# A decoder block's gated feed-forward part: up products formed twice on chip instead of stored raw and read back

## The diff under test

Only 4 of the 16 groups of up products (SPILLED) are stored raw. For the other 12, VectorE takes the maximum straight from PSUM in the up stage and the values are dropped; in the product-maximum stage TensorE forms them again from the stored parts of h, and ScalarE rounds them from PSUM. The rounded 16-bit up values of 12 groups are stored for the down stage, which loads these; those of the last four stay in SBUF. PSUM is used in pairs of banks, so a copy or a maximum takes 128x1024 at once. The parts of h have four buffers instead of two. In 13 of 32 pieces ScalarE rounds the sigmoid in place of VectorE. The product maximum is two passes over a whole group (128x3072, with an 8-bit throw-away output); the passes over absolute values are gone. The up scale is formed before the last requantised product. In the gate stage the load of h for three groups on is issued ahead of the stores of a group's raw gate values.

```diff
+SPILLED = 4
+        F_ORDER = [4, 0, 5, 6, 7, 1, 8, 9, 10, 2, 11, 12, 13, 3, 14, 15]
+        REDONE = [g for g in F_ORDER if g >= SPILLED]
+        KEPT_U = F_ORDER[-4:]
+        def pair_bank(k):
+            return psum[:, 2 * (k % 4):2 * (k % 4) + 2, :].rearrange("p a k -> p (a k)")
+        def products(pe, q, n, half, waits):
+            for c in range(3):
+                if waits is not None:
+                    waits(c)
+                for a in range(2):
+                    m = 2 * c + a
...
+                last.then_inc(s_raw, 1)
 # gate stage, SyncE
-                        if g + 2 < NG:
-                            load_h(g + 2)
                         store_x(g)
-                        for j in (2 * g, 2 * g + 1):
-                            if j >= KEPT:
-                                store_raw(False, j)
+                        if g + 3 < NG:
+                            load_h(g + 3)
+                        if g >= NG // 2:
+                            store_raw(g, 0)
+                            store_raw(g, 1)
 # up stage, ScalarE
-                        more = i < NG
+                        more = i < SPILLED
                         if more:
-                            copy(True, 2 * i, range(0, 2))
+                            copy(NG + i, 0)
                         gate(j)
...
+                        round_sigmoid(j + 1)
 # up stage, VectorE
+                    def up_maximum(i, c):
+                        q = NG + i
+                        if i < SPILLED:
+                            dve.wait_ge(s_copy, 3 * q + c + 1)
+                            src = raw_group(q)[:, c * PAIR:(c + 1) * PAIR]
+                        else:
+                            dve.wait_ge(s_raw, 3 * q + c + 1)
+                            src = pair_bank(3 * q + c)
+                        dve.tensor_reduce(out=up_max[:, 3 * i + c:3 * i + c + 1], in_=src, axis=AX.X, op=ALU.max,
+                                          apply_absolute_value=True).then_inc(s_umax, 1)
 # product-maximum stage
+                @block.tensor
+                def _(pe):
+                    for q in range(2 * NG, 2 * NG + len(REDONE)):
+                        pe.wait_ge(s_xld[q % XBUFS], 16 * ((q - NG) // XBUFS + 1))
+                        products(pe, q, q % XBUFS, 0, lambda c: free_of(pe, 3 * q + c - 4))
...
+                            q = 2 * NG + REDONE.index(g)
+                            for c in range(3):
+                                act.wait_ge(s_raw, 3 * q + c + 1)
+                                act.activation(f_u16(n)[:, c * PAIR:(c + 1) * PAIR], pair_bank(3 * q + c), ACT.Copy,
+                                               scale=st(C_U)).then_inc(s_u16, 1)
...
-                        if j in BY_ABS:
-                            largest(j, 0, p_abs[:, n % 2, :], u_abs[:, n % 2, :]).then_inc(s_omax, 1)
-                        else:
-                            largest(j, 0, p16[:, j, :], f_u16(j)).then_inc(s_omax, 1)
-                            largest(j, 1, p16[:, j, :], f_u16(j)).then_inc(s_omax, 1)
+                        for way in range(2):
+                            dve.tensor_tensor_reduce(out=o_all[:, k % 3, :], in0=keep[:, g * W2:(g + 1) * W2],
+                                                     in1=f_u16(n), scale=(1.0, -1.0)[way], scalar=0.0,
+                                                     op0=ALU.mult, op1=ALU.max,
+                                                     accum_out=o_max[:, way, n:n + 1]).then_inc(s_omax, 1)
 # down stage
-                                act.activation(u_d16[:, j % 2, :], u_raw[:, j % 2, :], ACT.Copy,
-                                               scale=st(C_U)).then_inc(s_du16, 1)
+                            sp.dma_start(u_d16[:, n % 2, :], u16_d[D_ORDER[n]]).then_inc(s_dul[n % 2], 16)
```

More of the change, by code:

```diff
@@ L152, in sem @@
             return top.enter_context(nc.semaphore(name))
-        banks = [top.enter_context(nc.psum_tensor(f"bank{n}", [P, 512], F32)) for n in range(8)]
+        psum = top.enter_context(nc.psum_tensor("banks", [P, 8, 512], F32))
+        banks = [psum[:, n, :] for n in range(8)]
         ident = sb("ident", [P, P])
@@ new lines, in decoder_kernel, with free_of @@
+        s_raw = sem("raw_pair_done")
+        s_copy = sem("raw_pair_copied")
+        s_umax = sem("up_pair_maximum_ready")
+        s_xld = [sem(f"x_parts_loaded_{n}") for n in range(XBUFS)]
+        s_gl = [sem(f"slot_loaded_{n}") for n in range(2)]
+        s_u16 = sem("f_up16_ready")
+        def free_of(eng, k):
+            q = k // 3
+            if q < NG + SPILLED:
+                eng.wait_ge(s_copy, k + 1)
+            elif q < 2 * NG:
+                eng.wait_ge(s_umax, 3 * SPILLED + k - 3 * (NG + SPILLED) + 1)
+            else:
+                eng.wait_ge(s_u16, u16_steps(F_ORDER.index(REDONE[q - 2 * NG]), k % 3))
@@ new lines, in u16_steps, with x_part @@
+        def u16_steps(n, c):
+            return sum(2 if g < SPILLED else 3 for g in F_ORDER[:n]) + c + 1
+        def x_part(n, hl, c):
+            return x_hl[:, n, hl, :].rearrange("p (b c t) -> p b c t", b=GB, c=NC)[:, :, c, :]
+        def products(pe, q, n, half, waits):
[4 more added lines that the diff above has]
+                    m = 2 * c + a
+                    bank = psum[:, 2 * ((3 * q + c) % 4) + a, :]
+                    cols = slice(half * FF + m * P, half * FF + (m + 1) * P)
+                    for k in range(NC):
+                        hi, lo = x_part(n, 0, k), x_part(n, 1, k)
+                        pe.matmul(bank, w_gu_t[:, k, 0, cols], hi, start=k == 0, stop=False)
+                        pe.matmul(bank, w_gu_t[:, k, 0, cols], lo, start=False, stop=False)
+                        last = pe.matmul(bank, w_gu_t[:, k, 1, cols], hi, start=False, stop=k == NC - 1)
+                last.then_inc(s_raw, 1)
@@ L1094, in decoder_kernel @@
             s_xl = sem("x_lo_ready")
[L1095 to L1100, removed]
+            s_xst = [sem(f"x_parts_stored_{n}") for n in range(XBUFS)]
+            s_rmax = sem("gate_piece_maxima_ready")
+            s_store = [sem(f"raw_stored_{n}") for n in range(2)]
             s_tg = sem("top_gate_steps")
             s_flag = sem("gate_pass_flag_ready")
-            s_gl = [sem(f"gate_loaded_{n}") for n in range(2)]
             s_g16 = sem("gate16_ready")
             s_sig = sem("sigmoid_ready")
-            s_s16 = sem("sigmoid16_ready")
+            s_s16 = sem("sigmoid16_by_vector_ready")
+            s_s16a = sem("sigmoid16_by_scalar_ready")
             s_p16 = sem("product16_ready")
@@ L1113, in decoder_kernel, with raw_group, slot_uses, by_scalar @@
             s_pm = sem("gate_pass_maximum_ready")
-            def staged(up, j):
-                return (PIECES - KEPT if up else -KEPT) + j
-            def gate_src(j):
-                return kept_raw[:, j, :] if j < KEPT else slot_in[:, j % 2, :]
+            def raw_group(q):
+                if q < NG // 2:
+                    return kept_raw[:, q * W2:(q + 1) * W2]
+                return stage[:, q % 2, :]
+            def slot_uses(q):
+                return (q - NG // 2) // 2
+            def gate_src(j):
+                return kept_raw[:, j * W:(j + 1) * W] if j < KEPT else slot_in[:, j % 2, :]
+            def by_scalar(j):
+                return j % 2 == 1 and j // 2 + 1 >= SPILLED
+            def rounded_by(j, scalar):
+                return sum(by_scalar(a) == scalar for a in range(j + 1))
             def when_needed(eng):
@@ L1182, in _ @@
                         sp.wait_ge(s_pg, PIECES)
[L1183 to L1193, removed]
+                    for i in range(NG):
+                        for h in range(2):
+                            if i < SPILLED:
+                                store_raw(NG + i, h)
+                            if KEPT <= 2 * i + h:
+                                load_gate(2 * i + h)
+                        if NG + XBUFS + i < 2 * NG + XBUFS:
+                            load_x(NG + XBUFS + i)
@@ L1195, in _ @@
+                    for n in range(2):
+                        sp.wait_ge(s_store[n], 32 * (NG // 4 + SPILLED // 2))
+                    sp.wait_ge(s_g16, PIECES)
+                    for n in range(2):
+                        sp.dma_start(slot_in[:, n, :], up_d[2 * F_ORDER[1] + n]).then_inc(s_gl[n], 16)
                 @block.tensor
                 def _(pe):
[L1197 to L1209, removed]
@@ L1211, in _ @@
                     for r in range(4):
                         pe.wait_ge(s_xl, r + 1)
-                        products(r, r, 1)
-                    with pe.Fori(1, NG // 4, 1) as q:
+                        products(pe, r, r, 1, lambda c: free_of(pe, 3 * r + c - 4) if 3 * r + c >= 4 else None)
+                    with pe.Fori(1, NG // 4, 1) as p:
                         for r in range(4):
-                            pe.wait_ge(s_xl, q * 4 + (r + 1))
-                            products(q * 4 + r, r, 1)
```

(175 more changed lines are left out.)

248 lines of the change are left out of this document (109 added, 139 removed).

## The program it belongs to

```python
def act_qdq(x):                       # 16-bit, one scale for the whole tensor
    qmax = 2.0 ** (ACT_BITS - 1) - 1.0
    scale = jnp.maximum(jnp.max(jnp.abs(x)) / qmax, 1e-12)
    return jnp.clip(jnp.round(x / scale), -qmax - 1.0, qmax) * scale

x = act_qdq(x)                                        # 8192 x 256
up = act_qdq(x @ lpbq_dequant(w_up).T)                # 8192 x 768
gate = act_qdq(x @ lpbq_dequant(w_gate).T)            # 8192 x 768
sig = fixed_qdq_u16(jax.nn.sigmoid(gate))
gate = act_qdq(gate * sig)
o = act_qdq(gate * up)
return o @ lpbq_dequant(w_down).T
```

## The kernel as it stood

| what | value |
|---|---|
| median of three runs | 1882.37 us (1880.41 to 1884.53) |
| profiled execution, own time | 1882.14 us |
| span of the profiled execution | 1880.3 us |
| busy in the span: TensorE, VectorE, ScalarE, GpSimd | 1494.6, 1606.0, 1290.9, 917.7 us |
| data moved by DMA | 279.17 MB |
| first maximum of a gate piece starts | 1299.7 us |
| gate maximum reduced (gate stage ends) | 1437.3 us |
| up maximum reduced (up stage ends) | 1623.4 us |
| first and last product maximum start | 1631.3 and 1730.8 us |
| end of the span (down stage ends) | 1880.3 us |

### One profiled run, no edit

The page is one execution under the profiler, slowest core; times in us unless marked ns, Lnnn a source line. Parts: engine busy times, 40 slices in busy tenths (PEclk is TensorE's granted clock), DMA queues, the critical chain, the costliest instruction groups (busy, mean ns, idle before and its releaser), DMA issues. The chain is left out here.

```text
span 1880.3 us, 51463 instructions
## 1 busy us (share of the span) xinstructions
PE 1494.6 (79%) x19716; PEld 1180.1 (63%) x19716; DVE 1606.0 (85%) x2805; ACT 1290.9 (69%) x2198; POOL 917.7 (49%) x891
## 2 busy tenths in 40 slices
PE   0279999999999999999999999875898987000998
PEld 0257888888888888888888888752333432000887
DVE  6668999999999999999999999854885987788786
ACT  0047777777777778777777777754654987687575
POOL 5036777877877777877777878860000000000000
PEclk9799999999999999999999999977999999555999
DMA  3043444444444344444343444212375777674686
GB/s 98 11 116 104 131 112 126 122 115 120 128 115 132 110 121 122 121 120 119 120 124 112 122 129 119 71 50 101 124 267 198 262 272 288 241 261 169 221 314 233
DMA packets 231495, 279.17 MB, mean 148 GB/s; under 512 B 52304, under 2 KB 184672, under 8 KB 231264
## 3 DMA queue, kind: packets, MB, share of 16 engines
q1 hardware_dynamic: 231264, 276.06, 45.5%
HBM read 160.70 MB, written 108.79 MB: 143 GB/s over the span
## 5 line engine op out<-in xcount | busy, mean ns | idle before, releaser
L1008 POOL TENSOR_TENSOR self_p_lo<-self_p,self_p_hi 128x512 f16<-128x512 f32 x256 | 297.2, 1161 | 109.1 <-ACT self_p L734 108.9
L994 POOL TENSOR_TENSOR cross_u<-cross_y,cross_mx 128x480 f32<-128x480 f32 x256 | 252.9, 988 | 136.1 <-DVE cross_mx L861 135.1
L1008 POOL TENSOR_TENSOR cross_p_lo<-cross_p,cross_p_hi 120x512 f16<-120x512 f32 x256 | 297.1, 1161 | 6.5 <-ACT cross_p L734 6.5
L1061 POOL PARTITION_ALL_REDUCE stats<-stats x5 | 1.8, 357 | 458.5 <-DVE stats L1054 445.4
L1608 PE MATMUL bank<-w_down_t,o_hi 128*128 128x256 f16 x384 | 106.0, 276 | 149.2 <-DVE o_lo L1575 148.9
L732 ACT ACTIVATE self_p_hi<-bank 128x512 f16<-128x512 f32 x256 | 152.4, 595 | 84.6 <-PE bank L602 84.5
L1206 PE MATMUL bank<-x_hl,w_gu_t 128*128 128x512 f16 x384 | 150.4, 392 | 55.9 <-DVE x_hl L1319 27.3
L732 ACT ACTIVATE cross_p_hi<-bank,shift 120x512 f16<-120x512 f32 x256 | 179.2, 700 | 16.7 <-PE bank L602 16.3
L847 DVE SCALAR_TENSOR_TENSOR self_u<-bank,self_mx 128x512 f32<-128x512 f32 x256 | 177.0, 691 | 8.9
L842 DVE TENSOR_REDUCE self_mx<-bank 128x4 f32<-128x512 f32 x256 | 174.3, 681 | 9.6 <-PE bank L568 9.0
L734 ACT ACTIVATE cross_p<-bank,shift 120x512 f32<-120x512 f32 x256 | 181.2, 708 | 0.0
(11 more groups left out here) (213 smaller groups left out, 5317.1 us busy)
## 6 DMA issues: line engine op xcount, KB each, us to landing
q_stack<-q_scratch SPq DMA_DIRECT2D x192, 128.0 KB, 2.7
raw_up_scratch<-stage SPq DMA_DIRECT2D x32, 768.0 KB, 3.4
f_up_in<-raw_up_scratch SPq DMA_DIRECT2D x32, 768.0 KB, 4.3
d_up_in<-raw_up_scratch SPq DMA_DIRECT2D x26, 768.0 KB, 6.6
q_scratch<-q_t SPq DMA_DIRECT2D x64, 256.0 KB, 2.7
x_scratch<-x SPq DMA_DIRECT2D x64, 256.0 KB, 2.1
k_blk<-k_scratch SPq DMA_DIRECT2D x192, 64.0 KB, 2.7
raw_gate_scratch<-stage SPq DMA_DIRECT2D x16, 768.0 KB, 3.7
```

Source lines behind the costliest of these rows:

```text
L994: pool.tensor_tensor(C.u[:, r, :].rearrange("p (h n) -> p h n", h=HU), C.y[:, r, :].rearrange("p (h n) -> p h n", h=HU), C.mx[:, r, :].uns ...
L1008: pool.tensor_tensor(att_.p_lo[0:n, kk % 4, :], att_.p32[0:n, kk % 2, :], att_.p_hi[0:n, kk % 4, :], ALU.subtract).then_inc(att_.s_lo, 1)
```

## Timing with the edit

Run time went down by 2.6%.

The changed kernel takes 1832.93 us (median; 1831.34 to 1835.84) against 1881.39 us for the kernel before: a ratio of 0.9742, with a 95% interval of 0.9724 to 0.976. The profiled spans are 1831.1 and 1880.3 us.

A forecast was written before the change was run, and what follows sets the result against it. The prediction took VectorE to bound the up and product-maximum stages, with ScalarE about level in up, and TensorE the down stage. Terms of -32, -3, -6 and -4 sum to -45 us: 1837 us, range 1820 to 1862.

The forecast's parts named there:

- Up stage, forecast -32: Gate maximum to up maximum: fewer raw stores end ScalarE's 25.0 us wait, most copies go; 186 becomes about 154 us.
- the scale chain and the ends: Up stage: some 18 us allowed on top of VectorE's 134 us of work.
- Product-maximum stage, forecast -3: VectorE sets this stage; TensorE's 12 groups, 93 us at full clock, hide behind its passes; together -3 us.
- the time ahead of the first pass: Start of the product-maximum stage: its 8 us shrink, as nothing has to be loaded first.
- The passes: Product-maximum stage on VectorE: 52 passes in 105 us become 32 over 3072 values, about 3.4 us each, 109 us.
- Gate stage, forecast -4: VectorE and matmul work stay; fewer, larger copies and earlier loads of h give -4 us.
- Down stage, forecast -6: TensorE busy 82 of 86 us in the steady part; fewer loads and no second rounding give only -6 us.
- The forecast's way to a slower kernel: Product-maximum stage: at half clock 432 matmuls take 186 us unhidden, kernel near 1912 us; chance of slower 0.06.

## Review

### Why the time came out as it did, and where the prediction missed

**Main cause.** The kernel became 49 us shorter, and 41 us of that come from the up stage (from the gate maximum to the up maximum, 186.1 to 144.7 us), for two reasons that were shown apart. First, the loads of raw gate pieces no longer stand behind a whole group of raw stores in SyncE's program order: with that order alone changed in the old kernel, ScalarE's wait for these loads fell from 25.0 to 8.7 us and the stage from 186.1 to 169.4 us, with every store still made. The first of a group's two loads was now issued 0.4 us behind the start of the first store, and not 3.8 us, as a second store and a load of parts of h had stood between. The Trainium skill, page "DMA: Bandwidth & Descriptors", section "Anatomy of one DMA — SWDGE (gpsimd) path", says that a semaphore wait is made by the issuing sequencer, before it hands the transfer over. The run with the changed order agrees with it for SyncE, at 16.7 us here. Second, ScalarE no longer copies 12 of 16 groups out of PSUM, and VectorE takes their maxima from PSUM: with these copies alone put back in the new kernel, the stage grew from 144.7 to 172.3 us.

**Up stage, forecast -32, measured -41.** The prediction named both, the wait that goes and the copies that go. It put the end of the wait down to fewer stores; the run with the changed order and all stores took off 16.3 of its 25.0 us. What the fewer stores add was not measured apart. The sum was mis-sized: it gave VectorE 134 us of work and 18 us to the scale chain and the ends, which is 152 and not the 154 that it wrote. Counted by line, the work came out as forecast, 57.1 us of maxima, 58.0 of products and 18.1 of roundings, 133.2 in all. But neighbouring records overlap (two maxima of 1.21 us take 2.35 us together), and one product now runs behind the up maximum, so VectorE was busy for 128.9 us of the stage; idle time was 15.8 us. The move of 13 roundings of the sigmoid to ScalarE has a part in this that no run took apart: left on VectorE they would add about 13 x 0.95 = 12 us to its work, by an estimate from the 19 that stayed.

**Product-maximum stage, forecast -3, measured +14 (109.4 to 123.7 us).** This step failed. The prediction let the time ahead of the first pass shrink from 8 us, "as nothing has to be loaded first". It grew to 14.6 us: TensorE's second forming of the up products sits behind the end of a program block, so it could begin only when VectorE's last requantised product of the up stage was done, 15.3 us after TensorE's own last matmul, and ScalarE had to wait for three pairs of banks one after the other. With the first group's matmuls moved ahead of that block's end alone, the start took 7.0 us and the stage 113.2 us. The passes were forecast at 109 us and took 109.1, but partly by luck: 105.2 us were passes, and 3.7 us were waits for ScalarE's rounding. And they were compared with 105 us for before, a stretch that ran about 4 us beyond the last pass; from first pass to product maximum it was 101.5 us. So the passes cost 7.6 us more, the start 6.7 us. VectorE's time in passes had been 89.2 us, as 12 of the 32 pieces had needed one pass over absolute values instead of two; its idle time among them fell from about 12 to 4 us.

**Gate stage, forecast -4, measured -15 (157.7 to 142.7 us).** The prediction put the small gain down to fewer, larger copies and earlier loads of h, and missed the buffers of the split h. Before, TensorE waited 27.3 us for these parts, 12.8 us of it after the first group. With four buffers, parts made two groups ahead and h loaded to match, in the old kernel alone and with its narrow copies, the stage fell from 157.7 to 141.6 us; nothing is left for the larger copies to explain. The order of the loads of h, which the prediction did name, is a condition for it: with these loads alone put behind the raw stores in the new kernel, ScalarE waited 26.8 us for h and the stage was back at 158.4 us.

**Down stage, forecast -6, measured -7.** 26 loads of 768 KB became 12 and ScalarE's second rounding went. The prediction expected little of it because TensorE had already been busy in 82 of 86 us of its steady part. The size agrees, but this stage was not taken apart by a run, so the cause of its 7 us is not shown.

**TensorE's clock.** The forecast's way to a slower kernel was a second forming at half pace. It did not come about: the granted clock was 0.90 over the stage, its idle ends included. Matmuls started every 0.43 us, the lower of the two levels (1.2 GHz), for 3 us after the 15.3 us of standing still and for about 4 us each after waits of 3.5 and 2.8 us, against 0.215 us otherwise. VectorE was busy with its passes through the latter two.

The total came within 5 us of the forecast, and that is luck: 11 us too little gain had been forecast in the gate stage, 9 in the up stage and 1 in the down stage, and 17 us too much in the product-maximum stage.

### What to carry to other kernels

Where one queue issues both stores that wait for late results and loads that the next step needs, move the load ahead of the store before removing any bytes; here that alone gave 15 us. Work that is moved to an idle engine in a later stage should begin before the barrier between the stages, or its first result becomes a new wait; here the first pass began 7.0 us into the stage instead of 14.6. A deeper set of buffers pays only if what feeds it runs as far ahead; here the stage took 142.7 us with the loads of h issued ahead of the raw stores and 158.4 us with them behind.

### What the runs showed of the hardware

VectorE read 1024 values from PSUM as fast as from SBUF: 1216 ns a maximum against 1212 ns. This differs from the Trainium skill, page "VectorE: DVE Perf Modes", section "The TRN2 errata — SBUF-src ops pay a fixed extra latency per instruction", whose cycle table gives an operation from PSUM 62 cycles more of fixed time than one from SBUF; the measurement decides.

A product-maximum pass took 1754 ns for 1536 values with an output of 4 bytes a value, and 3352 ns for 3072 with one of 1 byte. If the width of the output plays no part, this is (3352 - 1754) / 1536 = 1.04 ns a value, and 1754 - 1.04 x 1536 = 157 ns for the instruction itself. No run changed the width alone, so that the narrower output bought no time is not shown. The same section of the Trainium skill has a fit for another two-input operation, (N + 151) / 0.96 ns, which gives an estimate of 1757 and 3357 ns, close to both.

For ScalarE one copy of 128x1024 from PSUM took 1018 ns where one of 128x512 had taken 595 ns: the copy over two banks saved 172 ns for each pair, although no stage was shown to be shorter for it.
